# Mamba-2 decay matrices on Trainium2: exponentials taken head by head, with the negated column sums as bias

## Chip, cores and metric

The kernel runs on the 8 cores of one Trainium2 chip, all cores with one program and different data. The metric is the device time of one execution in microseconds (us), which is that of the slowest core; lower is better. A measured value is the median over several executions.

## What is computed

The reference is one block of a language model on an input of 2 rows of 2048 tokens with 256 channels: a bidirectional Mamba-2 layer (forward and reversed, each behind the same normalised input) and an FP6-quantised linear layer, each added to its input. The part that matters here is the chunked state-space product inside each direction. `Ab` is the step size times a negative rate, per token and head; a chunk has 128 tokens and there are 8 heads of 64 channels.

```python
def segsum(a):
    c = jnp.cumsum(a, axis=-1)
    d = c[..., :, None] - c[..., None, :]
    return jnp.where(mask, d, -jnp.inf)        # mask: lower triangle
Acum = jnp.cumsum(Ab, axis=-1)
L = jnp.exp(segsum(Ab))                        # per head, 128 x 128
Yd = einsum('bcln,bcsn,bhcls,bcshp->bclhp', C, B, L, Xd)
states = einsum('bcln,bhcl,bclhp->bchpn', B, exp(Acum[..., -1:] - Acum), Xd)
...
return (Yd + Yo).reshape(b, l, h, p)           # Yo: what the earlier chunks' state adds
```

`L` is the decay matrix: for each head, the exponential of (sum up to token l) minus (sum up to token s), masked to one triangle.

## The kernel before

**Division of the work.** Each core owns 512 tokens of one row (4 chunks) and computes its output in both directions. For the state that reaches its segment it also runs a lighter version over the other three segments of the row. So a core has four stages: loading and normalising (0 to about 25 us), projections, convolutions and step sizes (to about 68 us), the light segments' states (to about 88 us), and 8 chunk steps, n = 0 to 3 forward and 4 to 7 backward (to about 136 us). A tail of output projection and FP6 layer follows.

**Order.** Each engine has its own instruction stream, written out by hand-like lists in `ORDER` (L103 to L160). A word is a step, a function of that name; its n-th occurrence is called with index n, and the stream waits on semaphores inside each step. No engine overtakes itself: a waiting step holds all behind it.

**The decay matrices.** `cumulate` (TensorE, L653) gives running sums, which `take_sums` (VectorE, L965) copies to `cs`: tokens on partitions, one column per chunk, direction and head. `parts` (GpSimd, five steps, L1391) splits `cs` into three bf16 parts, `turn_parts` and `take_parts` turn them to `cT`. `front_e(n)` (TensorE, L729) then builds the exponent for the 8 heads of chunk n, 4 heads in each of two PSUM banks:

- L733 writes the mask, one product 512 columns wide;
- L738 adds the sums along the free axis, four products 128 wide, one for each head, with a column of the selector `selb` as stationary operand;
- L741 adds the negated sums that lie along the partitions, one product 512 wide, with `cT` as stationary and the negated selector as moving operand.

`decays(n)` (ScalarE, L1301) takes each bank through one exponential 128x512 into `ee` (two buffers). It waits until the diagonal product of chunk n-2 is done (`yd_ready`), and a bank can be filled again only after its exponential (`e_taken`). `make_m(n)` (VectorE, L1033) multiplies by the masked C·B products, and `diag_m(n)` (TensorE, L771, 8 products) multiplies by the inputs, on top of `diag_t(n)`, which brings in the skip term. `from_state` and `to_state` (TensorE) carry the state, with `decayed_yo`, `make_y`, `new_state` on VectorE and `decayed_inputs`, `decay_state`, `gate` on GpSimd; `square` and `scale_u` (ScalarE) with `rms_mean` and `rms_pow` (GpSimd) normalise.

**The change of direction.** Chunks 4 to 7 need the backward convolution, which ends in `silu_own(1)` (ScalarE, L1273: a table load and an activation over 128x3072). It stands behind `decays(4)` in ScalarE's list. `front_x(4)`, the first step of TensorE that reads it, follows `diag_m(3)`. The forward counterpart is `silu_own(0)`; it waits for the convolutions' last additions, `tap0_add` on GpSimd (L1425), each of which needs its `tap0_mul` on ScalarE (L1266). Other steps that are spoken of below: `take_lb` (ScalarE, L1278, turned B of a light segment), `take_z` (L1228), `skip` (L1294), `weight_high` (L1182), `turn_xn` (TensorE, L591), `project_x` (L611).

Of the kernel before, what the change touches and what calls it, by code (L numbers as in the profile page):

```python
# [6 lines left out]
ALU = mybir.AluOpType  # L7
# [87 lines left out]
def convs_through(s):  # L95
# [9 lines left out]
        turn_xn turn_xn project_x project_x turn_xn project_x turn_xn project_x project_x project_x project_dt  # L105
        project_x turn_xn turn_xn project_x project_x project_dt project_x turn_xn project_dt turn_lb turn_xn
        project_x turn_xn project_x project_dt project_x project_halo turn_weights project_x turn_lx project_x
        project_x project_x project_x project_x turn_lx project_x project_x turn_lb project_z cumulate
        project_z project_z turn_lx turn_lx light_state light_state turn_lx light_state light_state turn_lx
        project_z turn_lx light_state light_state turn_lx turn_lx light_state light_state turn_lb turn_lx  # L110
# [5 lines left out]
        diag_m turn_u turn_u out_proj out_proj turn_u out_proj turn_qd turn_qd ffn ffn turn_qd turn_qd ffn ffn""",  # L116
    "vector": """
        statistics group_shift statistics group_shift take_lo weight_low take_lo statistics group_shift tap1
        tap2 tap1 tap2 take_lo take_lo statistics tap1 weight_round tap2 weight_round group_shift tap1
        weight_round tap2 tap1 tap0 tap2 statistics tap1 tap1 tap2 group_shift weight_round take_lo take_lo  # L120
        tap1 weight_round tap2 take_lo tap2 weight_round tap0 take_lo tap1 tap1 tap2 tap2 take_lo tap1 take_dt
        own_front abs_dt tap1 soften own_front soften tap2 soften tap1 tap2 soften tap0 tap2 soften tap1
        soften tap2 own_front soften tap1 soften tap1 soften tap2 soften tap2 soften constants soften tap0
        tap1 soften tap2 soften sum_later tap1 sum_later tap2 sum_later sum_later sum_later tap1 sum_later
        tap1 tap2 tap2 take_sums tap0 light_weight weigh weigh weigh weigh tap1 tap2 weigh weigh weigh weigh
        weigh take_state take_parts weigh weigh weigh tap1 tap1 tap1 tap2 tap1 xs_dt take_state tap2 make_m
        xs_dt tap2 tap2 new_state decayed_yo tap0 make_y make_m xs_dt decayed_yo tap1 tap1 new_state make_y
        make_m tap2 tap2 tap0 tap0 decayed_yo xs_dt make_y new_state make_m decayed_yo xs_dt make_y xs_dt
# [54 lines left out]
def bimamba_fp6_kernel(nc, x_light, x_halo, x_own, w_in_t, w_out_t, w_ffn, cblock, out):  # L183
# [5 lines left out]
    with ctx:  # L189
# [14 lines left out]
        selb = sb("selb", [P, 2, W_SEG], BF16)  # L204
# [1375 lines left out]
```

## Time and profile before

| | |
|---|---|
| median of 3 executions | 160.47 us (160.04 to 162.68) |
| the profiled execution | 162.32 us |
| its spans, first to last instruction | 156.4 to 159.8 us; core 5 is the slowest |
| outside the slowest span | 162.32 - 159.8 = 2.5 us |
| busy share on core 5 | TensorE 89%, VectorE 78%, ScalarE 66%, GpSimd 62% |

The profile and all rows are of core 5 unless they name another. In the rows PE is TensorE, DVE VectorE, ACT ScalarE, POOL GpSimd; L with a number is a line of the kernel. Times count from the span's start. Instructions that follow each other overlap in their records, so that the step from start to start, not the duration, is what one adds to a queue.

### The profile page before, as it was taken

The page shows a single profiled execution, that of the slowest core. Times are in us where ns is not written, and L with a number is a line of the kernel's source. Part 1 is how long each engine was busy: PE and PEld are TensorE (multiplying, and loading weights), DVE is VectorE, ACT ScalarE, POOL GpSimd, SP SyncE. Part 2 cuts the span into 40 slices and gives each one's busy share as a digit, 9 for nine tenths or more (in the row PEclk, how much of TensorE's full clock was granted, in tenths as well). Part 3 has the DMA queues.
Part 4 walks back from the last instruction along what each step waited for, and adds up shares of the span by engine and source line. Part 5 has one row for each costly group of instructions (what it writes and reads, how often), then busy time and mean ns, then how long its engine had stood idle before and what let it go on. Part 6 is the DMA issues. An engine that isn't in the chain of part 4 may idle for free.

```text
span 159.8 us, 2704 instructions; the slowest of 8 cores (156.4 to 159.8 us)
## 1 busy us (share of the span) xinstructions
PE 142.3 (89%) x808; PEld 106.1 (66%) x808; DVE 124.1 (78%) x268; ACT 104.6 (66%) x165; POOL 98.5 (62%) x125
## 2 busy tenths in 40 slices
PE   7957499999999979999999999999999999984473
PEld 2335378989887747865656677876976778962341
DVE  1445738999999999939387999997566798499962
ACT  3064927999999999997979972489984522410010
POOL 1664986899754100189353669797897975765251
PEclk9999659999999999999999999999999999999879
DMA  5899920000000000000000000000000000000011
GB/s 141 180 277 314 348 121 4 2 0 2 2 0 0 4 2 0 0 0 0 0 4 0 0 4 0 2 0 4 2 0 0 0 4 0 0 2 0 2 63 68
DMA packets 3262, 6.21 MB, mean 39 GB/s; under 512 B 560, under 2 KB 1840, under 8 KB 3248
## 3 DMA queue, kind: packets, MB, share of 16 engines
q1 hardware_dynamic: 3248, 6.04, 12.5%
q8 instruction: 6, 0.10, 0.2%
q14 instruction: 8, 0.07, 0.1%
HBM read 5.52 MB, written 0.52 MB: 38 GB/s over the span
## 4 chain that ended last, share of the span: by engine, by line
PE 73%; issue 10%; DVE 6%; POOL 6%; ACT 4%; DVEq 0%; POOLq 0%; ACTq 0%
PE bank L574 19%; PE bank L775 9%; PE bank L699 7%; PE bank L827 5%; PE bank L751 4%; PE bank L759 3%; PE bank L600 3%; PE bank L767 2%; PE bank L690 2%; PE bank L738 2%; PE bank L724 2%; PE bank L639 2%; PE bank L741 2%; PE bank L733 2%; PE bank L637 2%
## 5 line engine op out<-in xcount | busy, mean ns | idle before, releaser
L574 PE MATMUL bank<-xnh,wih 128*128 128x512 f32 x42 | 18.8, 448 | 3.7 <-DVE xnl L891 2.0
L1425 POOL TENSOR_TENSOR space_o<-space_o,tap 128x512 f32<-128x512 f32 x11 | 14.5, 1331 | 7.6 <-DVE space_o L983 4.2
L574 PE MATMUL bank<-xnh,wil 128*128 128x512 f32 x42 | 17.3, 412 | 0.0
L574 PE MATMUL bank<-xnl,wih 128*128 128x512 f32 x42 | 17.3, 411 | 0.0
L775 PEld LDWEIGHTS bank<-space_x,space_a 128*128 128x128 f32 x128 | 15.3, 192 | 2.6 <-issue 2.3
L1252 ACT ACTIVATE bank<-bank,cb 128x512 f32<-128x512 f32 x21 | 15.7, 753 | 0.2
L775 PE MATMUL bank<-space_x,space_a 128*128 128x64 f32 x128 | 15.2, 272 | 0.0
L1012 DVE TENSOR_TENSOR space_x<-bank,wl 128x512 f32<-128x512 f32 x12 | 8.2, 689 | 6.9 <-PE bank L699 6.3
L983 DVE SCALAR_TENSOR_TENSOR bank<-space_a,cb,bank 128x512 f32<-128x512 f32 x18 | 13.1, 747 | 0.5 <-ACT bank L1252 0.5
L574 PEld LDWEIGHTS bank<-xnh,wih 128*128 128x128 f32 x42 | 8.5, 202 | 6.5 <-issue 3.0
L1307 ACT ACTIVATE space_a<-bank 128x512 f32<-128x512 f32 x16 | 9.0, 593 | 5.7 <-PE bank L741 5.6
L1425 POOL TENSOR_TENSOR space_b<-space_b,tap 128x512 f32<-128x512 f32 x8 | 10.3, 1294 | 3.8 <-ACT tap L1266 3.8
L699 PE MATMUL bank<-space_x,btl 128*128 128x512 f32 x24 | 11.6, 599 | 0.2 <-DVE st L1020 0.2
L1226 ACT ACTIVATE space_a<-bank 128x512 f32<-128x512 f32 x15 | 8.9, 604 | 4.0 <-PE bank L574 3.9
L1445 POOL TENSOR_TENSOR space_a<-space_a,sz 128x512 f32<-128x512 f32 x8 | 10.6, 1330 | 0.2
L983 DVE SCALAR_TENSOR_TENSOR space_o<-rawo,cb,space_o 128x512 f32<-128x512 f32 x15 | 10.8, 765 | 0.0
L1313 ACT ACTIVATE space_n<-space_a 128x512 f32<-128x512 f32 x8 | 5.0, 626 | 8.7 <-POOL space_a L1445 8.7
L1037 DVE SCALAR_TENSOR_TENSOR space_a<-space_a,bank 128x1024 f32<-128x1024 f32 x8 | 9.7, 1210 | 0.0
L574 PEld LDWEIGHTS bank<-xnl,wih 128*128 128x128 f32 x42 | 8.3, 198 | 2.1
L574 PEld LDWEIGHTS bank<-xnh,wil 128*128 128x128 f32 x42 | 8.5, 202 | 1.3
L1401 POOL CAST pc<-cs 128x64 bf16<-128x64 f32 x1 | 0.2, 237 | 14.7 <-DVE cs L967 14.7
L827 PE MATMUL bank<-tap 128*128 128x512 bf16 x22 | 7.9, 542 | 1.2 <-DVE tap L1169 1.2
(204 smaller groups left out, 419.6 us busy)
## 6 DMA issues: line engine op xcount, KB each, us to landing
space_x<-x_light SPq DMA_DIRECT2D x2, 512.0 KB, 9.2
space_o<-w_in_t SPq DMA_DIRECT2D x2, 384.0 KB, 6.5
cb<-cblock SPq DMA_DIRECT2D x1, 640.0 KB, 10.5
space_x<-x_light SPq DMA_DIRECT2D x2, 256.0 KB, 3.2
space_o<-w_in_t SPq DMA_DIRECT2D x1, 512.0 KB, 8.9
xo<-x_own SPq DMA_DIRECT2D x1, 512.0 KB, 10.8
wo<-w_out_t SPq DMA_DIRECT2D x1, 512.0 KB, 9.6
out<-space_a SPq DMA_DIRECT2D x4, 128.0 KB, 1.8
```

What stands on the lines that cost most here:

```text
L574: done = pe.matmul(place, left[a](kk), right[b](kk), start=(at == 0), stop=(at == len(pairs) - 1))
L699: pe.matmul(state_bank[:], btl[:, s % 2, t, :], xd[:, i % 2, :], start=(t == 0), stop=(t == Q - 1)).then_inc(light_done, 1)
L775: last = pe.matmul(yd_bank[:, h * HD:(h + 1) * HD], ee[:, n % 2, h * P:(h + 1) * P], xd[:, n % 2, h * HD:(h + 1) * HD], start=False, stop= ...
L827: pe.matmul(wide_bank[:], zeros[:, 0:P], zeros, start=True, stop=True)
L983: v.scalar_tensor_tensor(sum_out(k, which), raw_of(k, shift_of(k, which)), tap_weight(k, which), sum_in(k), ALU.mult, ALU.add).then_inc(do ...
L1012: v.tensor_tensor(heads(xd[:, i % 2, :]), heads(x_bank(i)[:]), over_heads(wl[:, i * HEADS:(i + 1) * HEADS]), ALU.mult).then_inc(lx_taken, 1)
L1037: v.scalar_tensor_tensor(heads(ee[:, n % 2, :], P), heads(ee[:, n % 2, :], P), 1.0, g_bank[:, cols].unsqueeze(1).to_broadcast([P, HEADS, P ...
L1226: a.activation(to, proj_bank(k)[:], ACT.Copy).then_inc(x_taken, 1)
L1252: a.activation(proj_bank(k)[:], proj_bank(k)[:], ACT.Identity, scale=tap_weight(k, PAD), bias=c("conv_b", k, 1)).then_inc(act_center_made, 1)
L1307: a.activation(ee[:, n % 2, half * DI:(half + 1) * DI], e_bank(half)[:], ACT.Exp).then_inc(e_taken, 1)
L1425: g_.tensor_tensor(conv_of(k), conv_of(k), tap[:, i % 2, :], ALU.add).then_inc(pool_conv_done, 1)
L1445: g_.tensor_tensor(yy[:, n % 2, :], yy[:, n % 2, :], sz[:, chunk(n), :], ALU.mult).then_inc(gated, 1)
```

## The change

The negated sums are no longer added by TensorE. They go into the exponential as its bias, one value per partition. A bias is the same for all columns of an instruction, so there is one exponential of 128x128 for each head in the place of one of 128x512 for four heads. A GpSimd step `negate` makes the negated copy `ncs` of `cs`. The lists in `ORDER` are written anew for all engines.

```diff
 def front_e(n):
     ...
     for h in range(HEADS // 2):
         i = chunk(n) * HEADS + half * HEADS // 2 + h
-        pe.matmul(e_bank(half)[:, h * P:(h + 1) * P], selb[:, 0, i:i + 1].to_broadcast([P, P]),
-                  cT[:, direction(n), :], start=False, stop=False, skip_group_check=True)
-    lo = chunk(n) * HEADS + half * HEADS // 2
-    pe.matmul(e_bank(half)[:].rearrange("p (h l) -> p h l", l=P), cT[:, direction(n), :],
-              selb[:, 1, lo:lo + HEADS // 2].unsqueeze(2).to_broadcast([P, HEADS // 2, P]),
-              start=False, stop=True, skip_group_check=True).then_inc(e_ready, 1)
+        last = pe.matmul(e_bank(half)[:, h * P:(h + 1) * P], selb[:, i:i + 1].to_broadcast([P, P]),
+                         cT[:, direction(n), :], start=False, stop=(h == HEADS // 2 - 1),
+                         skip_group_check=True)
+    last.then_inc(e_ready, 1)

 def constants(i):
     ...
-    v.tensor_copy(selb[:, 0, :], c("sel")).then_inc(consts_made, 1)
-    v.tensor_scalar(selb[:, 1, :], c("sel"), -1.0, None, ALU.mult).then_inc(consts_made, 1)
+    v.tensor_copy(selb[:], c("sel")).then_inc(consts_made, 1)

 def decays(n):
     ...
+    act.wait_ge(negated, 1)
     for half in range(2):
         act.wait_ge(e_ready, 2 * n + half + 1)
-        a.activation(ee[:, n % 2, half * DI:(half + 1) * DI], e_bank(half)[:], ACT.Exp).then_inc(e_taken, 1)
+        for h in range(HEADS // 2):
+            col = direction(n) * W_SEG + chunk(n) * HEADS + half * HEADS // 2 + h
+            at = half * DI + h * P
+            last = a.activation(ee[:, n % 2, at:at + P], e_bank(half)[:, h * P:(h + 1) * P], ACT.Exp,
+                                bias=ncs[:, col:col + 1])
+        last.then_inc(e_taken, 1)

+def negate(i):
+    pool.wait_ge(sums_taken, 1)
+    g_.tensor_scalar(ncs[:], cs[:], -1.0, None, ALU.mult).then_inc(negated, 1)
```

Of the lists, these stretches matter below. ScalarE, from the second light segment's end to the last exponential:

```diff
-take_z take_z tap0_mul own_back tap0_mul center tap0_mul tap0_mul first_state take_lb
-silu_light tap0_mul tap0_mul tap0_mul take_lb take_z silu_own center center decays skip take_ob center
-tap0_mul decays decays square decays tap0_mul square scale_u scale_u decays silu_own square skip
-take_ob scale_u square decays square decays scale_u decays square ...
+take_z take_z take_x tap0_mul center tap0_mul tap0_mul take_lb own_back tap0_mul first_state
+silu_light tap0_mul silu_own take_lb center take_z center tap0_mul decays skip take_ob decays decays
+center square tap0_mul decays square scale_u tap0_mul scale_u decays silu_own square skip take_ob
+scale_u decays square decays scale_u square decays square ...
```

TensorE, the chunk steps, and its early part:

```diff
-turn_xn turn_xn project_x project_x turn_xn project_x turn_xn project_x project_x project_x project_dt
+turn_xn turn_xn project_x project_x turn_xn turn_xn project_x project_x project_x project_x project_dt
 ...
-turn_lx turn_parts light_state turn_lx light_state front_e turn_ob front_x light_state light_state
-front_e front_x make_g from_state diag_t front_x to_state front_x diag_m front_e from_state diag_t
-to_state diag_m front_e diag_t from_state diag_m front_e to_state front_e diag_t from_state diag_m
-front_x make_g turn_ob front_x front_x from_state diag_t to_state diag_m to_state front_x from_state
-front_e diag_t diag_m front_e diag_t from_state to_state diag_m turn_u from_state diag_t out_proj
-diag_m ...
+light_state turn_lb turn_lx turn_lx turn_ob light_state light_state front_e light_state light_state
+front_x make_g front_x front_x front_e from_state diag_t diag_m to_state front_x front_e diag_t
+from_state diag_m front_e diag_t to_state front_e diag_m from_state to_state front_e diag_t diag_m
+from_state front_x front_x turn_ob from_state make_g front_x diag_t to_state diag_m to_state front_e
+diag_t front_x from_state diag_m to_state front_e from_state diag_t diag_m turn_u from_state diag_t
+out_proj diag_m ...
```

In the early part ScalarE's list now begins `take_hi weight_high take_hi weight_high` (before: `weight_high take_hi weight_high take_hi`). GpSimd's list has `tap0_add parts tap0_add parts negate tap0_add parts parts tap0_add parts` where it had `parts parts tap0_add tap0_add tap0_add tap0_add parts parts tap0_add parts`. On VectorE two `tap1` of the last convolution set come ahead of the last light-segment products, and `constants` comes ahead of the softplus steps.

## Rows read from the trace of the kernel before

**Rows 1.** Cores: span and mean granted TensorE clock of core 0 and core 5.
```profile
core 0: 156.7 us, clock 0.967
...
core 5: 159.8 us, clock 0.968
```
**Rows 2.** Stretches: length, busy PE, PEld, DVE, ACT, POOL, clock, DMA share, GB/s.
```profile
85.00:97.00 12.00, 12.00 (x85) 8.59 (x84) 11.40 (x18) 9.75 (x15) 7.83 (x8) 1.00 0.01 1
97.00:108.00 11.00, 11.00 (x84) 8.20 (x83) 11.00 (x17) 6.45 (x13) 9.77 (x11) 1.00 0.00 1
108.00:122.00 14.00, 14.00 (x98) 10.43 (x97) 9.94 (x14) 11.63 (x16) 12.20 (x14) 1.00 0.01 2
122.00:136.00 14.00, 13.98 (x104) 11.32 (x101) 11.05 (x15) 5.52 (x12) 10.02 (x13) 1.00 0.00 1
```
**Rows 3.** TensorE in order of time, early: start, length, engine, line, operation, idle before.
```profile
18.36 1.09 PE L600 MATMUL bank<-cb,space_x 128*128 128x128 f32 x4 [2.84 <-issue]
...
19.67 0.63 PE L574 MATMUL bank<-xnh,wil 128*128 128x512 f32 x1
...
24.56 0.40 PE L574 MATMUL bank<-xnl,wih 128*128 128x512 f32 x1
```
**Rows 4.** Chain that ended last, half of one front_e: start, length, what.
```profile
96.86 0.22 PE bank L733
97.08 0.22 PE bank L738 x4
97.30 0.22 PE bank L741
```
**Rows 5.** ScalarE's groups by form: count, busy us, mean ns, idle before.
```profile
L1307 ACT ACTIVATE space_a<-bank 128x512 f32<-128x512 f32 x16 | 9.0, 593 | 5.7 <-PE bank L741 5.6
...
L1266 ACT ACTIVATE tap<-space_a,cb 128x512 f32<-128x512 f32 x12 | 8.7, 722 | 0.1
...
L1324 ACT ACTIVATE space_a<-bank 128x512 f32<-128x512 f32 x4 | 2.4, 598 | 7.3 <-PE bank L789 7.3
...
L1329 ACT ACTIVATE space_a<-bank 128x256 f32<-128x256 f32 x4 | 1.5, 383 | 11.2 <-PE bank L805 11.2
...
L1286 ACT ACTIVATE st<-bank,cb 128x512 f32<-128x512 f32 x2 | 1.3, 686 | 0.5 <-PE bank L699 0.5
...
L1219 ACT ACTIVATE rawo<-space_a,cb 128x5 f32<-128x5 f32 x3 | 0.7, 295 | 0.0
```
**Rows 6.** ScalarE in order of time.
```profile
70.92 0.68 ACT L1219 ACTIVATE rawo<-space_a,cb 128x5 f32<-128x5 f32 x3
...
75.01 1.27 ACT L1286 ACTIVATE st<-bank,cb 128x512 f32<-128x512 f32 x2 [0.52 <-PE bank L699]
...
83.01 2.77 ACT L1275 ACTIVATE space_o<-space_o 128x3072 f32<-128x3072 f32 x1
...
88.49 1.09 ACT L1307 ACTIVATE space_a<-bank 128x512 f32<-128x512 f32 x2
...
109.65 2.77 ACT L1275 ACTIVATE space_o<-space_o 128x3072 f32<-128x3072 f32 x1
```
**Rows 7.** GpSimd in order of time.
```profile
67.25 0.24 POOL L1401 CAST pc<-cs 128x64 bf16<-128x64 f32 x1 [14.69 <-DVE cs L967]
...
79.74 2.51 POOL L1425 TENSOR_TENSOR space_o<-space_o,tap 128x512 f32<-128x512 f32 x2 [2.77 <-ACT tap L1266]
```
**Rows 8.** TensorE in order of time: the change of direction, and the last diagonal product.
```profile
112.77 0.61 PE L724 MATMUL bank<-cb,space_o 128*128 128x128 f32 x4
...
134.30 1.89 PE L775 MATMUL bank<-space_x,space_a 128*128 128x64 f32 x16
```
**Rows 9.** VectorE in order of time: the negated selector, and the tail's first steps.
```profile
58.55 0.17 DVE L842 TENSOR_SCALAR selb<-cb 128x32 bf16<-128x32 f32 x1
...
136.23 0.69 DVE L1056 TENSOR_TENSOR space_a<-bank,space_a 128x512 f32<-128x512 f32 x1 [0.25 <-PE bank L775]
...
139.30 0.41 DVE L1088 TENSOR_SCALAR space_b<-space_b,tmv,trs 128x256 f32<-128x256 f32 x1 [1.82 <-POOL trs L1480]
```

More of the change, by code:

```diff
@@ L137 @@
-    "scalar": """
-        weight_high take_hi weight_high take_hi take_x tap0_mul center take_x center exp_alog weight_high
-        tap0_mul take_hi take_hi weight_high take_x take_x center take_x tap0_mul center tap0_mul center
-        take_x light_pad center take_x take_hi center tap0_mul take_x take_hi center silu_light take_hi take_x
-        take_x center take_lb take_hi light_pad center take_x tap0_mul center take_x take_hi center exp_dt
-        take_halo take_x center tap0_mul take_weights tap0_mul take_x center tap0_mul take_x center take_x
-        center take_x tap0_mul take_x center center silu_light take_x center take_x center take_x take_z
-        exp_coef take_z take_z tap0_mul own_back tap0_mul center tap0_mul tap0_mul first_state take_lb
-        silu_light tap0_mul tap0_mul tap0_mul take_lb take_z silu_own center center decays skip take_ob center
-        tap0_mul decays decays square decays tap0_mul square scale_u scale_u decays silu_own square skip
-        take_ob scale_u square decays square decays scale_u decays square take_uT square take_uT take_uT
-        square take_uT take_xdT take_xdT take_xdT take_xdT""",
@@ new lines @@
+        project_x turn_xn project_x turn_xn project_dt project_x project_x turn_xn project_dt turn_xn
+        project_x turn_lb turn_xn project_dt project_x project_halo turn_lx project_x turn_lx turn_weights
+        project_x project_x project_x project_x project_x project_x project_x project_x project_z cumulate
+        project_z project_z turn_lb turn_lx light_state turn_lx light_state light_state turn_lx light_state
+        turn_parts turn_lx turn_lx project_z light_state light_state turn_lx light_state turn_lx turn_lx
@@ new lines @@
+    "scalar": """
+        take_hi weight_high take_hi weight_high take_x tap0_mul center weight_high take_x take_hi center
+        take_hi tap0_mul take_x weight_high center take_x center tap0_mul take_x take_x light_pad exp_alog
+        center center tap0_mul take_x take_hi center take_x take_hi center silu_light take_x take_hi center
+        tap0_mul take_x take_hi tap0_mul center take_hi take_x light_pad take_lb center exp_dt take_x tap0_mul
+        center take_halo take_x tap0_mul center tap0_mul take_x tap0_mul center take_x center tap0_mul take_x
+        center take_x center take_x center silu_light take_x take_x center center take_weights take_z exp_coef
+        take_z take_z take_x tap0_mul center tap0_mul tap0_mul take_lb own_back tap0_mul first_state
+        silu_light tap0_mul silu_own take_lb center take_z center tap0_mul decays skip take_ob decays decays
+        center square tap0_mul decays square scale_u tap0_mul scale_u decays silu_own square skip take_ob
+        scale_u decays square decays scale_u square decays square take_uT square take_uT take_uT square
+        take_uT take_xdT take_xdT take_xdT take_xdT""",
@@ L348, in bimamba_fp6_kernel @@
         dt_summed, later_step = sem("dt_summed"), sem("later_step")
+        negated = sem("negated")
         a_summed, sums_taken, coef_made, wl_made = sem("a_summed"), sem("sums_taken"), sem("coef_made"), sem("wl_made")
@@ L1488, in _ @@
             does = dict(fills=fills, weight_low=weight_low, weight_scale=weight_scale, add_bias=add_bias,
-                        group_rstd=group_rstd, normalise=normalise, parts=parts,
+                        group_rstd=group_rstd, normalise=normalise, parts=parts, negate=negate,
                         pool_center=pool_center, tap0_add=tap0_add, decayed_inputs=decayed_inputs,
```

71 lines of the change are left out of this document (34 added, 37 removed).

## The prediction

> **What bounds the kernel now.** I looked first at the cores, then at busy time by stretches, then at the chain of waits, and last at single engines in order of time. The cores [rows 1] show that the slowest, core 5, is 3.1 us behind core 0. The reader finds the cause in TensorE's early part [rows 3]: after a gap of 2.84 us core 5's projections take 0.63 us apiece, later 0.40, the granted clock having gone to the lower of its two levels (1.2 in place of 2.4 GHz). That is a matter of this execution; from there on the two cores do the same, shifted. So I take the profiled execution, 159.8 us of span and 2.5 us around it, as 162.3, and explain the 1.85 us by which it stands over the median of 160.47 by this stretch. Differences that I work out inside it are taken off the median.
>
> By stretches [rows 2] TensorE has no idle time between 85 and 136 us: 50.98 of 51. This is the stage of the change. But VectorE is nearly as full in its first half (22.4 of the 23 us from 85 to 108), and ScalarE has 33.35 of 51 us. ScalarE's share is what matters: it is the engine that gets the work.
>
> **What is taken from TensorE.** In the chain of waits half a front_e is three equal pieces of 0.22 us [rows 4]: mask, four narrow products, negated sums. The third goes. There are 16 halves: 16 x 0.22 = 3.5 us off an engine that has no slack there. If nothing else held the stage, this would be the gain.
>
> **What ScalarE gets.** Now it has 16 exponentials of 512 columns; a pair takes 1.09 us and one 0.593 [rows 5, 6], so the step from start to start is 0.497, and a chunk costs 0.99 us. After it there are 8 per chunk, of 128 columns with a bias that is read per partition. No row has that form. The price per column comes from two forms that differ in width alone: (598 - 383) / 256 = 0.84 ns [rows 5], so 384 columns fewer are 0.321 us less. Bounds: the exponential as it is, without the operand, gives 0.497 - 0.321 = 0.176 us per step. The nearest row reads a bank, writes the same memory and has one per-partition operand: L1286, where two take 1.27 us and one 0.686 [rows 5, 6], a step of 0.584; less 0.321 it is 0.263. If nothing of its duration overlapped, 0.686 - 0.321 = 0.365. I take 0.263, as that form differs only in width and function, and keep both ends. A chunk then costs 8 x 0.263 = 2.10 us, 1.11 more than now; all eight cost 8.9 us more. ScalarE's idle time in the four stretches is 17.65 us, of which 8.5 lie after 122, where it has little left to do. So up to the change of direction it becomes about as full as TensorE.
>
> One form speaks for a dearer step: with a per-partition operand but from the other memory, three activations of 5 columns take 0.68 us, one 0.295 [rows 5, 6], a step of 0.19, and 123 columns more make 0.30. The Trainium skill ("ScalarE: Activation LUTs", section "What ACT_TABLE_LOAD costs") has an activation with a pointer bias at about 280 ns plus 0.833 ns per column, and an overlap of 93 ns between neighbours; by estimate 0.294 us per step here, against the change, and close to this second row rather than to the first. The slope agrees with the 0.84 ns of the rows.
>
> **The path to the change of direction.** Between the two silu_own activations (the first ends at 85.7, the second begins at 109.65 [rows 6]) ScalarE has 24.0 us, of which 2.25 + 4.55 = 6.8 are idle [rows 2]; so 17.2 us are work. After the change, between the same two:
> - five chunks' exponentials add 5 x 1.11 = 5.55;
> - take_lb, take_z and one tap0_mul move from ahead of silu_own(0) to behind it. The first two are banks taken like the exponential, 0.5 us each; the third is 0.722 less the usual 0.1 overlap [rows 5]. Together 1.6;
> - of the idle time some stays. Going through the new lists with the durations of now, exponentials of chunk 2 wait for their front_e, about 1.5 us; the other waits are filled.
>
> That is 17.2 + 5.55 + 1.6 + 1.5 = 25.85 us. The start is earlier than now: silu_own(0) waits for the last tap0_add on GpSimd. Today two of these run from 79.74 to 82.25, after a wait for ScalarE's products [rows 7], and two ScalarE steps stand between. In the new list one product comes ahead of first_state and the first addition with it, so that only one addition (2.51 / 2 = 1.25 us) follows the last product, which comes about when the first does now, at some 79.2. silu_own(0) then begins at 80.5 and ends 2.77 later [rows 6], at 83.3, against 85.7. So the second silu_own begins at 83.3 + 25.85 = 109.15, 0.5 us earlier than now, and front_x(4), now at 112.77 to 112.9 behind diag_m(3) [rows 8], can begin at 111.9, because diag_m(3), with six shortened front_e behind it, is done by about 110.5. The gain there is 1.0 us, not the 2.6 of six chunks' products: ScalarE eats the difference.
>
> **Behind it.** From front_x(4) to the last diag_m's end (112.8 to 136.0) TensorE works 23.2 us. Two front_e stand in this part, 4 halves, 0.88 us less. The exponentials of chunk 5 come out at about 119.5, when TensorE wants the bank for front_e(6); those of chunk 7 are needed some 5 us after they are there. So this 0.88 counts in full: together 1.9 us at the last diag_m.
>
> **The rest.** The tail hangs on make_y(7), at 136.23, and the first rounding at 139.30 [rows 9]; it is the same work in a slightly other order and moves along: 0, bounds -0.5 to +0.5. GpSimd's negate is a 128x64 operation like the cast of 0.24 us [rows 7], and it comes where this engine has just waited 14.69 us; the exponentials need its result some 18 us later: 0; were it to stand in a full queue, 0.24. VectorE loses one selector copy of 0.17 us at most [rows 9]: 0. In the early lists ScalarE's first take_hi goes ahead of weight_high, and turn_xn goes ahead of a project_x. TensorE waits there anyway [rows 3], and what comes out by 25 us is the same set of steps: 0, bounds -0.5 to +0.5, apart from the clock, a rival below.
>
> Sum: 160.47 - 1.0 - 0.88 = 158.6 us; on the profiled execution 162.3 - 1.9 = 160.4. It is 1.2% less; a measurement of this kernel can tell about 2% from no change.
>
> **Rivals.**
> 1. *ScalarE binds nowhere.* Price 0.176 or so, or more overlap than in L1286. TensorE then gives back all: 160.47 - 3.5 = 157.0. For it: in the row of today's exponentials half of the idle time (5.6 us) is ScalarE waiting for TensorE [rows 5]. Against it: VectorE is full up to 108 [rows 2], and the form with the operand costs 0.087 us more per step in the nearest row.
> 2. *The dearer step, 0.30.* Forty exponentials up to the change of direction cost 40 x 0.037 = 1.5 us more, of which about 0.6 falls into the wait that was left. front_x(4) begins 0.9 later, and the gain is 1.0 us: 159.5. It is also the case that the Trainium skill's page on ScalarE, named above, stands for.
> 3. *The other side: decays becomes the bound, and slower.* With 0.365, 40 x 0.102 = 4.1 us more, 1.5 of it into the idle time: silu_own(1) ends 2.1 us later than now, front_x(4) begins 1.6 later, less 0.88, and front_e(6) now waits 0.9 for its bank: 1.6 slower, 162.1. It decides from a step of about 0.335, where 48 steps have eaten 1.9 + 1.5 us. For it: each bank is handed over only after its fourth exponential. Against it: no pair in ScalarE's rows fails to overlap.
> 4. *The clock.* The new early order lets TensorE wait for the second turn_xn with project_x unissued, which lengthens the gap of 2.84 us; if then every execution has a core that goes to 1.2 GHz, as core 5 here, the slowest loses about 2 us of which 1.9 come back: 160.4. Against: core 0 did the same steps at the full clock in that stretch.
> That the change doesn't do what it says I see no way for: the products are gone from the code.
>
> **Chances.** Forecast 0.42, rival 1 0.16, rival 2 0.20, rival 3 0.12, rival 4 0.10. Below 157.3 (2% faster) lies most of rival 1 (0.12) and the good side of the forecast (0.10): 0.22. Above 163.7 lies the far end of rival 3 and a mishap of the orders: 0.06. The rest, 0.72, is within 2%. The range takes rival 1 with the tail's good bound, 156.4, and rival 3, 162.0.
>
> **What would show it.** Right: activations of 128 columns at L1307's successor with a step of 0.25 to 0.28 us; ScalarE with under 2 us of idle time between the two silu_own; TensorE waiting at front_x(4) for it; silu_own(1) about half a microsecond earlier. Wrong: TensorE without a gap from 85 to the last diag_m, and that 3 us earlier (rival 1); a step of 0.30 or more, and the silu later than now (rivals 2 and 3); projections of 0.63 us on several cores (rival 4); a change that stands already before 80 us, which none of this has.

## Result and profile after

| | before | after |
|---|---|---|
| median of 4 executions each, same chip | 160.51 us (160.04 to 162.68) | 164.64 us (163.99 to 180.92) |
| ratio, 95% interval | | 1.0216 [1.0154, 1.0278] |
| the profiled execution | 162.32 us | 164.89 us |
| its spans | 156.4 to 159.8 us | 157.8 to 162.6 us |

The change makes the kernel slower, by 4.1 us. The forecast was 158.6, its range ended at 162.0. (The 180.92 is a disturbed execution and not in the ratio.)

The cores come first, as before [rows 1].

```profile
core 0: 157.9 us, clock 0.966
core 1: 161.7 us, clock 0.947
core 2: 162.2 us, clock 0.947
core 3: 158.3 us, clock 0.966
core 4: 157.8 us, clock 0.968
core 5: 162.6 us, clock 0.948
core 6: 158.8 us, clock 0.957
core 7: 158.9 us, clock 0.968
```

There are two groups. Cores 1, 2 and 5 take about 4 us longer than the others, at a lower mean clock. So there are two questions: what happened to these three, and why the other cores aren't faster than before either.

**The slow cores.** Stretches of 2 us, first of core 5, then of core 4 (columns as in [rows 2]; the clock is the third value from the end):

```profile
42.00:44.00 2.00, 2.00 (x15) 1.86 (x15) 2.00 (x5) 1.98 (x4) 2.00 (x3) 1.00 0.00 0
44.00:46.00 2.00, 2.00 (x10) 1.77 (x9) 1.97 (x13) 1.34 (x4) 0.48 (x1) 0.53 0.03 8
46.00:48.00 2.00, 2.00 (x8) 1.81 (x9) 2.00 (x3) 1.37 (x4) 1.28 (x1) 0.50 0.00 0
48.00:50.00 2.00, 2.00 (x7) 1.51 (x7) 0.52 (x2) 0.31 (x1) 0.00 (x0) 0.50 0.00 0
50.00:52.00 2.00, 2.00 (x12) 1.82 (x11) 0.64 (x1) 2.00 (x4) 0.96 (x1) 0.76 0.00 0
```
```profile
44.00:46.00 2.00, 2.00 (x14) 1.69 (x14) 2.00 (x9) 2.00 (x5) 0.43 (x1) 1.00 0.00 0
46.00:48.00 2.00, 2.00 (x15) 1.66 (x13) 2.00 (x5) 2.00 (x7) 1.39 (x2) 1.00 0.00 0
```

On core 5 TensorE's granted clock drops to half, the lower of its levels (1.2 in place of 2.4 GHz), from 44 to 51 us, amid the projections; VectorE and ScalarE then run dry (0.52 and 0.31 of 2 us). `cumulate` begins at 67.50 there and at 62.65 on core 4, 4.85 us apart, and the spans are 4.8 apart: nothing is caught up later. Not all of this is the clock's: the last `project_dt`, just ahead of the fall, already begins 1.13 us later on core 5 (41.26) than on core 4 (40.13). Core 7 shows the price by itself. It does the same steps 0.17 us ahead of core 5 and keeps its clock there. The first row of each pair is the beginning of this `project_dt`, the second that of `cumulate`; core 5, then core 7:

```profile
41.26 0.25 PE L640 MATMUL bank<-wdt,xnh 128*128 128x16 f32 x1
...
67.50 0.36 PE L661 MATMUL bank<-asb,cb 128*128 128x96 f32 x2
```
```profile
41.09 0.25 PE L640 MATMUL bank<-wdt,xnh 128*128 128x16 f32 x1
...
63.60 0.36 PE L661 MATMUL bank<-asb,cb 128*128 128x96 f32 x2
```

So the fall costs 3.90 - 0.17 = 3.7 us; for core 2 beside core 6 and core 1 beside core 3, each the nearest in time, it comes to 3.5. No core of the kernel before falls in this stretch. What TensorE did just ahead of it on core 5, in order of time:

```profile
42.82 0.26 PE L640 MATMUL bank<-wdt,xnh 128*128 128x16 f32 x1
42.93 0.25 PE L642 MATMUL bank<-wdt,xnl 128*128 128x8 f32 x1
...
43.82 0.39 PE L577 MATMUL bank<-xnh,wih 128*128 128x512 f32 x1
44.05 0.56 PE L577 MATMUL bank<-xnh,wil 128*128 128x512 f32 x1
44.41 0.63 PE L577 MATMUL bank<-xnl,wih 128*128 128x512 f32 x1
```

TensorE is hardly ever idle here: from 36.65 to 43.04 it does two `project_dt` (each 8 products of 16 columns and 8 of 8), transposes and one `project_x`, with 0.12 us of idle time in all. In the kernel before the same two `project_dt` have two `project_x` between them. Core 7 does the same steps and keeps its clock, so chance has a part; in the two other executions of the ratio the cores 3 us or more behind the fastest are others, 1 and 4 in one and 7 in the other. The Trainium skill ("TensorE: Matmul & The Clock Gate", section "Part 1: The HAM clock gate") says that the throttled state is the default, that activity releases it, and that the point at which it changes varies, as the timer behind it is free-running. The trace agrees as to the chance: three cores of eight with one program. It also shows the fall with next to no idle time ahead of it.

**The other cores.** Times on core 4, which in both kernels has no fall of the clock between 19 us and the last `diag_m`, beginning with ScalarE after:

```profile
78.48 2.77 ACT L1275 ACTIVATE space_o<-space_o 128x3072 f32<-128x3072 f32 x1 [1.44 <-POOL space_o L1435]
...
85.95 2.17 ACT L1311 ACTIVATE space_a<-bank,ncs 128x128 f32<-128x128 f32 x8
...
107.86 2.76 ACT L1275 ACTIVATE space_o<-space_o 128x3072 f32<-128x3072 f32 x1
```

On the page of core 5 the exponentials are one group, the answer to L1307 in [rows 5]:

```profile
L1311 ACT ACTIVATE space_a<-bank,ncs 128x128 f32<-128x128 f32 x64 | 17.6, 400 | 3.0 <-PE bank L741 2.9
```

Eight exponentials take 2.17 us and one takes 0.400, so the step is (2.17 - 0.40) / 7 = 0.253 us. TensorE in the kernel before, core 4: `diag_m(3)`, `front_x(4)`, `diag_m(4)` and `diag_m(7)`:

```profile
108.44 1.93 PE L775 MATMUL bank<-space_x,space_a 128*128 128x64 f32 x16
110.21 0.61 PE L724 MATMUL bank<-cb,space_o 128*128 128x128 f32 x4
...
115.01 1.89 PE L775 MATMUL bank<-space_x,space_a 128*128 128x64 f32 x16
...
131.76 1.89 PE L775 MATMUL bank<-space_x,space_a 128*128 128x64 f32 x16
```

And after:

```profile
99.69 0.63 PE L768 MATMUL bank<-cb,dx 128*128 128x128 f32 x4 [0.54 <-DVE space_a L1056]
...
104.18 1.10 PE L752 MATMUL bank<-st,space_o 128*128 128x512 f32 x2 [0.34 <-DVE st L1046]
...
108.19 1.97 PE L776 MATMUL bank<-space_x,space_a 128*128 128x64 f32 x16 [0.50 <-DVE space_a L1037]
110.00 1.08 PE L752 MATMUL bank<-st,space_o 128*128 128x512 f32 x2
110.91 1.04 PE L727 MATMUL bank<-cb,space_o 128*128 128x128 f32 x8
...
115.71 1.90 PE L776 MATMUL bank<-space_x,space_a 128*128 128x64 f32 x16
...
131.59 1.89 PE L776 MATMUL bank<-space_x,space_a 128*128 128x64 f32 x16
```

TensorE, which had no idle time, now waits three times for VectorE, 1.38 us, so `diag_m(3)` begins only 0.25 earlier. Then `from_state(3)`, which stood ahead of `diag_m(3)`, comes behind it (110.00), and `front_x(4)` begins 0.70 later than before. From `diag_m(4)` to `diag_m(7)` it is 15.88 us where it was 16.75. The same stretches as in [rows 2], core 4:

```profile
85.00:97.00 12.00, 12.00 (x85) 8.67 (x84) 12.00 (x18) 10.18 (x31) 7.43 (x7) 1.00 0.01 1
97.00:108.00 11.00, 9.79 (x72) 6.80 (x71) 10.90 (x16) 10.29 (x28) 10.10 (x10) 1.00 0.00 1
```

VectorE has 22.90 of the 23 us. At the end the last `tail_out` begins at 155.22, before at 154.60. Counted from `cumulate` that is 92.57 us where it was 91.99; the medians over all eight cores are 92.5 and 92.0. So behind `cumulate` the change loses about half a microsecond, and the rest of the 4.1 us lies ahead of it.

### The profile page after: what moved, and what is told of

Read it like the earlier page. It is cut to its first block, busy times and chain, and to the rows that moved or that the text cites. A ratio compares the mean times of both kernels' runs of the same rounds, so it can differ in the third digit from the quotient of the medians.

```text
span 162.6 us, 2726 instructions; the slowest of 8 cores (157.8 to 162.6 us)
## 1 busy us (share of the span) xinstructions
PE 143.9 (88%) x792; PEld 106.4 (65%) x792; DVE 126.8 (78%) x267; ACT 112.8 (69%) x213; POOL 100.5 (62%) x126
## 4 chain that ended last, share of the span: by engine, by line
issue 17%; DVE 15%; POOL 15%; PE 12%; ACT 5%; DVEq 0%; POOLq 0%; ACTq 0%
DVE space_o L983 4%; PE bank L577 4%; POOL space_a L1455 3%; POOL space_o L1435 3%; DVE space_a L1037 2%; PE bank L776 2%; DVE bank L983 2%; POOL trs L1490 2%; POOL space_a L1495 2%; ACT tap L1266 1%; ACT space_o L1271 1%; POOL space_n L1449 1%; PE bank L752 1%; PE bank L814 1%; PE bank L760 1%
## 5 line engine op out<-in xcount | busy, mean ns | idle before, releaser
L1311 ACT ACTIVATE space_a<-bank,ncs 128x128 f32<-128x128 f32 x64 | 17.6, 400 | 3.0 <-PE bank L741 2.9
L577 PE MATMUL bank<-xnh,wil 128*128 128x512 f32 x42 | 17.8, 423 | 0.0
L1226 ACT ACTIVATE space_a<-bank 128x512 f32<-128x512 f32 x15 | 8.8, 595 | 6.7 <-PE bank L577 6.7
L983 DVE SCALAR_TENSOR_TENSOR space_o<-rawo,cb,space_o 128x512 f32<-128x512 f32 x15 | 11.8, 813 | 0.5 <-POOL space_o L1427 0.5
L1455 POOL TENSOR_TENSOR space_a<-space_a,sz 128x512 f32<-128x512 f32 x8 | 11.1, 1382 | 1.8 <-DVE space_a L1056 1.8
L1199 ACT ACTIVATE xnh<-bank 128x512 fp32r<-128x512 f32 x8 | 4.8, 600 | 8.7 <-PE bank L603 8.7
L1335 ACT ACTIVATE space_a<-bank 128x256 f32<-128x256 f32 x4 | 1.5, 385 | 11.9 <-PE bank L806 11.9
```

Of the source, the lines that this page charges most:

```text
L577: done = pe.matmul(place, left[a](kk), right[b](kk), start=(at == 0), stop=(at == len(pairs) - 1))
L983: v.scalar_tensor_tensor(sum_out(k, which), raw_of(k, shift_of(k, which)), tap_weight(k, which), sum_in(k), ALU.mult, ALU.add).then_inc(do ...
L1199: a.activation(xnh[:, g % 2, :, t0 * P:(t0 + 2) * P], turn_bank(i)[:].rearrange("p (k t) -> p k t", k=KD), ACT.Copy).then_inc(hi_taken, 1)
L1226: a.activation(to, proj_bank(k)[:], ACT.Copy).then_inc(x_taken, 1)
L1311: last = a.activation(ee[:, n % 2, at:at + P], e_bank(half)[:, h * P:(h + 1) * P], ACT.Exp, bias=ncs[:, col:col + 1])
L1455: g_.tensor_tensor(yy[:, n % 2, :], yy[:, n % 2, :], sz[:, chunk(n), :], ALU.mult).then_inc(gated, 1)
```

## Experiments

Theory when they began: (A) the new early lists bring the lower clock, some 3.5 us of the 4.1; (B) ScalarE's exponentials eat what TensorE gains. The rival to B that came up on the way: (C) VectorE is the next bound. Every kernel was timed beside the kernel before on its chip; ratios are to that. The table gives, for one core without a fall of the clock between its `cumulate` and its `diag_m(7)`, the beginning of each step in us, counted from that `cumulate`; so early differences drop out.

| kernel | core | silu_own(1) | diag_m(3) | diag_m(4) | diag_m(7) | last tail_out | ratio |
|---|---|---|---|---|---|---|---|
| before | 4 | 44.47 | 45.83 | 52.40 | 69.15 | 91.99 | 1 |
| after | 4 | 45.21 | 45.54 | 53.06 | 68.94 | 92.57 | 1.0216 |
| e1 old lists | 6 | 46.63 | 47.13 | 54.30 | 72.12 | 94.99 | 1.0256 |
| e2 new lists, old code | 0 | 44.97 | 46.11 | 53.63 | 70.21 | 94.62 | 1.0414 |
| e3 early lists old | 4 | 46.02 | 46.35 | 53.86 | 69.75 | 93.32 | 1.0055 |
| e5 e3, wide, two products | 0 | 45.05 | 46.35 | 53.87 | 69.74 | 93.30 | 1.0041 |
| e6 e3, narrow, three | 0 | 46.91 | 46.91 | 54.58 | 71.16 | 95.08 | 1.0194 |
| e7 e3, wide, three | 1 | 45.81 | 46.89 | 54.41 | 70.99 | 95.05 | 1.0128 |
| e8 e3, old tail | 4 | 45.99 | 46.31 | 53.83 | 69.72 | 92.88 | 1.0044 |
| e9 e3, short taps | 4 | 45.41 | 45.38 | 53.08 | 68.97 | 92.84 | 0.9985 |
| e10 e5, short taps | 1 | 44.00 | 45.06 | 52.58 | 68.46 | 92.11 | 0.9958 |
| e11 before, short taps | 4 | 44.49 | 45.84 | 52.38 | 69.11 | 92.40 | 0.9979 |
| e12 late narrow | 1 | 44.49 | 45.84 | 52.40 | 70.23 | 93.24 | 1.0121 |
| e13 e12, scale_u first | 4 | 44.47 | 45.82 | 52.39 | 68.98 | 91.99 | 0.9983 |
| e14 e13, new order late | 3 | 44.49 | 45.84 | 52.42 | 69.55 | 92.37 | 1.0080 |

### The clock and the lists: e1 to e4, e17, e15, e16

**e1** has the changed code with all lists as before.

```diff
-ORDER = {...}   # after
+ORDER = {...}   # before, with negate behind the second parts in "gpsimd"
```

> The new exponentials with the lists of before on all engines; GpSimd's negate stands behind the second of the five parts steps. Theory A (the time was lost by the lists: in the stretch around 36 to 44 us TensorE has mostly narrow products and transposes, and some cores then go to 1.2 GHz): no core below 1.0 of the granted clock between 44 and 52 us, all spans within 156.5 to 159, time 159 to 161 us. Theory B (the change itself costs: ScalarE's 64 exponentials hold the stage up): no clock loss either, but the last diagonal product 2 us or more later behind the running sums than before (69.1 us), time 162 to 165.

165.63 us against 161.96, ratio 1.0256 [1.0201, 1.0312]. No core falls at 44 us, yet `diag_m(7)` is 2.97 us later than before. TensorE now waits where it never did; core 6:

```profile
106.74 0.38 PE L731 MATMUL bank<-negmask,identb 128*128 128x512 bf16 x1 [1.09 <-ACT space_a L1306]
...
126.61 0.63 PE L763 MATMUL bank<-cb,dx 128*128 128x128 f32 x4 [1.68 <-DVE space_a L1051]
```

The first is `front_e` waiting for a bank that the exponentials still hold; the second is a chain that e12 takes apart. In the old order the exponentials do cost, about 3 us. Cores 0, 2 and 4 lose their clock at 127 us, behind the second wait, and their `diag_m(7)` comes another 1.7 us later; this takes the time above what theory B expected.

**e2** is the reverse, the code of before with the new lists (negate left out).

> The lists of after with the code of before: the third product of each front_e and the 16 wide exponentials are back, negate is left out. Theory A: the clock falls on some of the cores between 44 and 52 us as in the changed kernel, spans there about 161 to 163, time 163 to 166. Theory B: no such cores, time 159 to 161.

168.36 us, ratio 1.0414 [1.0350, 1.0478]. The lower clock at 44 us comes back with the lists alone, in the profiled execution on one core, core 6:

```profile
44.00:46.00 2.00, 2.00 (x10) 1.80 (x9) 1.99 (x13) 1.32 (x4) 0.32 (x1) 0.50 0.03 8
46.00:48.00 2.00, 2.00 (x8) 1.71 (x8) 2.00 (x3) 1.20 (x4) 1.28 (x1) 0.50 0.00 0
```

**e3** takes the changed code and keeps the old lists up to `project_z(2)` on TensorE, `take_sums` on VectorE, `tap0_mul(10)` on ScalarE and the last `parts` on GpSimd; from there on the new ones.

> The changed kernel, with the lists of before up to the running sums and their three parts (the first 67 us or so), and its own from there on. Theory A: the clock stays, all spans 155.5 to 158.5, the last diagonal product 67 to 68.5 us behind the running sums (before 69.1, after 68.95), time 157.5 to 160. Theory B: like the changed kernel without its clock loss at best, the last diagonal product at 69 to 70, time 161 to 163.

162.64 us against 161.96, ratio 1.0055 [1.0014, 1.0095]. No core falls at 44 us. So the early lists carry the larger part of the loss; but without them about half a per cent of loss is left, and the gain that theory A expected (157.5 to 160) doesn't come. (About 0.8 us of it is the seam: `silu_own(0)` begins 16.67 us behind `cumulate` where it is 15.83 after the whole change.)

**e4** moves one `project_dt` apart from the other.

```diff
-... project_dt project_x project_halo ...
+... project_x project_dt project_halo ...
```

> The changed kernel with one pair exchanged in TensorE's list: the last project_dt (32 narrow products) stands behind project_x 11 (6 wide ones), not ahead of it, as it did before. Theory A in its narrow form (two project_dt with only one project_x between them and the next are what lets the clock fall): no core below 1.0 between 44 and 52 us in any run, all spans 157.5 to 159, time 160 to 161.5. If the clock falls for another reason: some cores at 161 to 163 again, time 163 to 165.

164.66 us, ratio 1.0179 [1.0121, 1.0237]. The fall remains on cores 2, 5, 6 and 7, only later and shorter (3.4 us, between 45.7 and 50.4). That narrow form of the theory fell. (A `project_dt` is 16 narrow products, not 32 as the expectation has it.)

**e17** keeps all new lists and adds wide products between and behind the two `project_dt`.

```diff
 def products(...):
+    for _ in range(again):      # 6 for project_x(10) and project_x(11)
+        pe.matmul(place, left[0](0), right[0](0), start=True, stop=False, skip_group_check=True)
```

> The changed kernel with all its lists, and the first product of project_x(10) and project_x(11) issued seven times in place of once: 12 wide products more (512 columns, 0.23 us each, 2.8 us of TensorE) between and behind the last two project_dt, which change no result. Theory (the narrow products of two project_dt with few wide ones between them bring the lower clock): no core shows it at 44 to 52 us; every core is 1.5 to 2.8 us later than the undisturbed ones of the changed kernel, ratio 1.010 to 1.020. Rival (the wide products are not what is missing): the clock falls on some cores, ratio 1.030 or more.

164.75 us against 160.61, ratio 1.0242 [1.0185, 1.0300]. In the profiled execution no core falls from 44 to 52 us any more; the shortest span, on core 0, is 160.4, 2.6 over the 157.8 of the changed kernel, about the 2.8 that was put in. The expected ratio was too low, since two cores now fell at 28 us. So with these 12 products the clock held in that stretch on all eight cores. They also move all that follows, so this doesn't isolate what in the order brings the fall.

**e15** gives back TensorE's early list alone, **e16** keeps TensorE's new one and gives back the three others.

> The changed kernel with TensorE's list alone as before up to the projections' end; the other engines keep their new early lists. Theory (the order in TensorE's own list makes its clock fall at 44 to 50 us): no core shows the lower clock there, and the ratio is as with all early lists old, 1.003 to 1.010. Rival (it is the arrival of what the other engines feed): the clock falls on some cores, 1.015 or more.

> The reverse: the changed kernel with the old early lists on VectorE, ScalarE and GpSimd and only TensorE's list new. Theory (TensorE's order): the clock falls at 44 to 50 us on some cores and the ratio is 1.015 or more. Rival (the other engines' lists): no core falls, 1.003 to 1.010.

1.0332 [1.0287, 1.0376] and 1.0602 [1.0547, 1.0657]. In e15 three cores fall, from 51 to 55 us, and six at 27 to 29; in e16 five fall, the first at 43, the last back at 58. But the mixed lists bring waits of their own: ahead of the falls TensorE of core 3 waits 1.67 us for ScalarE in e15 and 1.77 us for VectorE in e16. So these two don't say which engine's list is to blame.

### The exponentials or VectorE: e5 to e7, e9 to e11

**e5**, **e6** and **e7** complete e3 to a square: exponentials narrow or wide, products two or three. In e5 the negated sums are left out.

```diff
 # e5 and e7, decays
-    for h in range(HEADS // 2): ... a.activation(ee[...], e_bank(half)[:, h * P:(h + 1) * P], ACT.Exp, bias=ncs[...])
+    a.activation(ee[:, n % 2, half * DI:(half + 1) * DI], e_bank(half)[:], ACT.Exp)
 # e6 and e7, front_e: the third product as before; e6, negate
-    g_.tensor_scalar(ncs[:], cs[:], -1.0, None, ALU.mult)
+    g_.tensor_scalar(ncs[:], cs[:], 0.0, None, ALU.mult)
```

> As the changed kernel with the old early lists, but each bank goes through one exponential of 512 columns without a bias; the third product stays away, so the negated sums are left out of the exponent. Theory (the exponentials on ScalarE hold back the second silu_own and eat what TensorE gives): five chunks' exponentials before silu_own(1) are 5 x 1.1 us cheaper, so front_x(4) comes 2 to 4 us earlier, and the ratio to the kernel before is 0.975 to 0.99. Rival (the new order of the chunk stage itself, or VectorE, holds it; the exponentials hide): the ratio stays at 1.00 to 1.007 as with the narrow exponentials.

> As the changed kernel with the old early lists, but TensorE adds the negated sums again by its third product, and the narrow exponentials read a bias column that is zero: ScalarE's price without TensorE's gain. Theory (ScalarE is the bound up to the change of direction, TensorE after it): of 16 x 0.22 = 3.5 us only the part that TensorE was bound by comes back, 1 to 2.5 us over 162.6, ratio 1.010 to 1.022. Rival 1 (TensorE bound everywhere): all 3.5 us, 1.026 or more. Rival 2 (ScalarE bound everywhere): 1.0055, no difference.

> The computation of the kernel before (third product, wide exponentials), with the lists of the changed kernel from the projections' end on and the old early lists. Theory: the new lists of the chunk stage are made for a short front_e; with the long one TensorE holds them up, by what the undisturbed cores showed with all new lists, 2.5 to 3 us: ratio 1.014 to 1.022. Rival (the new lists are as good for the old code once TensorE keeps its clock): 0.995 to 1.007.

Against 161.25: 161.61, 164.46 and 163.50 us, ratios 1.0041 [0.9995, 1.0087], 1.0194 [1.0144, 1.0244] and 1.0128 [1.0090, 1.0166]. With e3 this reads: in the new order the narrow exponentials cost nothing (`diag_m(7)` at 69.75 and 69.74), although `silu_own(1)` comes 0.97 us earlier with the wide ones. The third product costs 1.4 us (69.75 to 71.16) and 1.25 (69.74 to 70.99). Theory B fell for the new order. (The ratio of e6 lies where its expectation put it, but by luck: ScalarE as the bound, from which it was worked out, is what e5 refutes.) TensorE's waits are those of the changed kernel in e5 too, and all three name VectorE; core 0:

```profile
100.51 0.63 PE L763 MATMUL bank<-cb,dx 128*128 128x128 f32 x4 [0.55 <-DVE space_a L1051]
...
105.00 1.10 PE L747 MATMUL bank<-st,space_o 128*128 128x512 f32 x2 [0.34 <-DVE st L1041]
...
109.02 1.97 PE L771 MATMUL bank<-space_x,space_a 128*128 128x64 f32 x16 [0.50 <-DVE space_a L1032]
```

e7 also shows the price of the new order by itself: with the old code in it, `diag_m(7)` is 70.99 - 69.15 = 1.84 us later than in the old order, 0.8 of that the seam.

So VectorE was relieved: **e9** is e3, **e10** is e5 and **e11** the kernel before, each with `tap1`, `tap2` and `tap0` of the backward convolution on 64 columns of 512 (the rest of its sums is left out, and in e10 the negated sums as in e5).

```diff
 def one_tap(k, which, before, done):
+    w = 64 if k >= IN_BANK else SEG
-    v.scalar_tensor_tensor(sum_out(k, which), raw_of(...), tap_weight(k, which), sum_in(k), ...)
+    v.scalar_tensor_tensor(sum_out(k, which)[:, 0:w], raw_of(...)[:, 0:w], tap_weight(k, which), sum_in(k)[:, 0:w], ...)
```

> As the changed kernel with the old early lists, but VectorE's tap1, tap2 and tap0 of the backward convolution (15 instructions) cover 64 columns in place of 512; the rest of that convolution's sums is left out. Theory (VectorE, full from 84 to 108 us, sets make_m(3) and so diag_m(3); ScalarE's silu_own(1), whose end coincides with front_x(4), stands right behind as a second bound): with narrow exponentials diag_m(3) comes 1 to 1.5 us earlier, front_x(4) only by what silu_own(1) allows, 0.3 to 0.6 us; ratio 1.000 to 1.004. Rival (VectorE is the only bound): 1.5 us or more, ratio 0.996 or less. Second rival (VectorE doesn't bind): no difference, 1.005.

> The same shortened taps, with one exponential of 512 columns per bank and no bias (negated sums left out). Both bounds are then eased: by the theory front_x(4) comes 1.5 to 2.5 us earlier than with either alone, ratio 0.988 to 0.995. Rival (something else holds the stage, as the order or the state's chain): as with the short taps alone, 1.000 or more.

> The kernel before with the same shortened taps. If TensorE was its bound throughout, as its 50.98 busy of 51 us say, nothing is won: ratio 0.998 to 1.002. If VectorE was as much its bound up to 108 us, 0.5 to 1.5 us: 0.990 to 0.997.

Against 161.17: ratios 0.9985 [0.9949, 1.0022], 0.9958 [0.9907, 1.0008] and 0.9979 [0.9934, 1.0023]. The medians of these runs spread more than they differ, so the table tells more. In the kernel before, nothing moves (`diag_m(3)` 45.83 to 45.84, `diag_m(4)` 52.40 to 52.38): TensorE was the bound there, as its row said. In the changed kernel's order `diag_m(3)` comes 0.97 us earlier and `diag_m(4)` 0.78; with wide exponentials both 1.29. VectorE is what held the new order, and the exponentials stand right behind it, at about half a microsecond (53.08 against 52.58).

### The tail: e8

e8 is e3 with the old order of VectorE and GpSimd behind the last `decayed_yo` and `add_bias(0)`.

> The changed kernel with the old early lists and also the old order of VectorE and GpSimd behind the last decayed_yo. Theory (the new order of the tail costs what the undisturbed cores show between the last diag_m and the end, 23.6 in place of 22.9 us): 0.5 to 0.7 us less than with the new tail, ratio 0.999 to 1.003. Rival (the longer tail follows from the chunk stage, as make_u and x2_sum come late, whatever their order): no difference, 1.005.

162.00 us against 161.25, ratio 1.0044 [1.0006, 1.0083]: not to be told from e3's 1.0055. On core 4 `diag_m(7)` to the last `tail_out` takes 23.16 us, with the new order (e3) 23.57, in the kernel before 22.84. The eight cores of each run spread by some 0.5 us, but the medians, 23.2, 23.7 and 22.9, say the same: half of the tail's loss or a little more is the order.

### The change for the last chunks alone: e12 to e14

If TensorE alone binds behind the change of direction, the change should pay there. **e12** is the kernel before with two products and narrow exponentials for chunks 6 and 7 only.

```diff
 # front_e
+    if n < 6: ...third product...
 # decays
+    if n < 6: ...one exponential of 512 columns, as before...
```

> The kernel before, with its lists (and negate in GpSimd's), where only chunks 6 and 7 take the change: two products and eight exponentials; chunks 0 to 5 as before. Theory (behind the change of direction TensorE alone is the bound and ScalarE has room): 4 x 0.22 = 0.88 us less at the last diag_m and as much at the end, ratio 0.993 to 0.996. Rival (the later exponentials hold make_m(6) or make_m(7) up): 1.000 to 1.006.

163.07 us against 161.17, ratio 1.0121 [1.0082, 1.0161], the other way. Up to `diag_m(4)` all is as before; then, on core 1, ScalarE and TensorE:

```profile
120.28 2.15 ACT L1314 ACTIVATE space_a<-bank,ncs 128x128 f32<-128x128 f32 x8
122.28 0.77 ACT L1327 ACTIVATE space_b<-space_a,rr 128x512 f32<-128x512 f32 x1
```
```profile
124.78 0.63 PE L767 MATMUL bank<-cb,dx 128*128 128x128 f32 x4 [1.68 <-DVE space_a L1056]
```

`scale_u(3)` stands behind the eight exponentials and is 1.05 us later for them, counted from `cumulate`. VectorE's `decayed_yo(5)` (not 6, as the next expectation has it) writes the buffer that `scale_u(3)` reads and waits 3.30 us for it (2.21 before); `make_y`, its PSUM bank and so `diag_t(6)` on TensorE follow. ScalarE had room, yet a longer step pushed back what stands behind it in the queue. It is the second wait of e1, to the hundredth. On four cores the clock fell at 124 us after it.

**e13** swaps two words of ScalarE's list.

```diff
-... square decays scale_u decays ...   # decays(6) scale_u(3) decays(7)
+... square scale_u decays decays ...
```

> As the late narrow one (chunks 6 and 7 take the change, the rest as the kernel before), with one swap in ScalarE's list: scale_u(3) goes ahead of decays(6). Theory (the late narrow one lost because scale_u stood behind eight exponentials, and decayed_yo(6) on VectorE, make_y and diag_t(6) behind it waited): TensorE's wait of 1.68 us at diag_t(6) goes, and the 0.88 us of the products come through: ratio 0.993 to 0.997. Rival (the exponentials of chunk 6 hold make_m(6) up all the same): 1.003 or more.

161.71 us against 161.97, ratio 0.9983 [0.9947, 1.0018]. The 1.68 us wait is gone, so this cause is shown; the gain is 0.17 us at `diag_m(7)`, not 0.88. Most of the rest went into new waits, 0.58 us, for the banks that chunk 6's exponentials hold (core 4):

```profile
122.45 0.38 PE L731 MATMUL bank<-negmask,identb 128*128 128x512 bf16 x1 [0.24 <-ACT space_a L1314]
...
123.40 0.39 PE L731 MATMUL bank<-negmask,identb 128*128 128x512 bf16 x1 [0.34 <-ACT space_a L1314]
```

**e14** also takes TensorE's order behind `diag_m(4)` from the changed kernel.

> As the late narrow one with scale_u first, and TensorE's list behind diag_m(4) in the order of the changed kernel: front_e(6) ahead of front_x and from_state, to_state ahead of front_e(7). Theory (with the swap alone front_e(7) waited 0.24 and 0.34 us for the banks that chunk 6's exponentials still held): these waits go, diag_m(4) to diag_m(7) takes 15.9 us as in the changed kernel where it took 16.75 before, and the end comes 0.7 to 0.9 us earlier: ratio 0.993 to 0.997. Rival (the rest of the chain, as VectorE's make_y and GpSimd's gate, takes it up): 0.998 to 1.002.

162.36 us against 160.61, ratio 1.0080 [1.0041, 1.0119]; neither the theory nor its rival. `to_state`, moved ahead of `front_e(7)`, now waits for GpSimd (core 3, TensorE, then GpSimd's `decayed_inputs` that it reads):

```profile
123.01 1.10 PE L759 MATMUL bank<-space_x,bto 128*128 128x512 f32 x2 [1.17 <-issue]
```
```profile
121.86 1.04 POOL L1445 TENSOR_TENSOR space_x<-space_x,coef 128x512 f32<-128x512 f32 x1
```

The trace names no releaser, but the product begins 0.11 us after that instruction's end. On three cores (1, 6 and 7) the clock then fell, at 123 to 127 us. None of these versions beats the kernel before by more than can be measured; e13 is level with it.

## Why the prediction was wrong

**The clock, the step that failed.** Rival 4 placed the danger at the second `turn_xn`, near 18 us, priced it at 160.4, and gave it 0.10; the early lists were otherwise costed at 0, within 0.5. The clock did cost the time, but at 44 us, where neither the rows quoted nor the text looked, and 3.5 to 3.7 us on each core that it struck, not 2. Behind `cumulate` the kernel lost 0.5 us at the median of the cores, 0.6 on core 4. The other 3.5 of the 4.1 us lie ahead of it: the slowest of eight sets the time, and in the executions compared it stood at 161.8 to 162.6 us while most cores stood near 158. e2 shows the fall with the lists alone, e3 shows it gone with the old ones, e17 shows it gone with the new lists and 12 more wide products. Which engine's list is to blame stays open. Of the prediction's own signs of being wrong, "a change that stands already before 80 us" came true; the 0.06 for "a mishap of the orders" covered the time that was measured, without a mechanism.

**The exponential's price was right.** 0.263 us per step, measured 0.253. (384 columns at 0.84 ns are 0.3225 us, not 0.321, which changes nothing here; and the 5.6 us that rival 1 calls half of ScalarE's idle time are a third of the 17.65.) The estimate worked out from the Trainium skill ("ScalarE: Activation LUTs", section "What ACT_TABLE_LOAD costs"), 0.294, was further off; the nearest row of the trace was the better guide. Rivals 2 and 3, by a dearer step, fall with it.

**The path to the change of direction was wrong by 1.7 us.** `front_x(4)` was to come 1.0 us earlier and came 0.70 later.
- `silu_own(0)` was to begin 2.5 us earlier: it began 1.96 earlier (80.44 to 78.48). The two `silu_own` were to stand 28.65 us apart, and stood 29.38 (26.64 before). So the second was 0.78 later, not 0.5 earlier. Of ScalarE's idle time between them 2.9 us stayed where 1.5 were forecast.
- That wasn't what bound, though: in e5 it came 0.97 earlier, and nothing moved. What bound was the sentence on `diag_m(3)`, "with six shortened front_e behind it, is done by about 110.5", 2.3 us earlier than on that core before. It began 0.25 earlier, and `from_state(3)`, which the new list puts between it and `front_x(4)`, was left out of the reckoning. The prediction read that VectorE is "nearly as full in its first half (22.4 of the 23 us)" and then let ScalarE alone eat the gain. An engine with 0.6 us of room in 23 can let through about that much of a gain on its neighbour, as long as its own work stays the same; 0.25 came. e9 to e11 show that VectorE is what held it: it doesn't bind before the change, and does after it. TensorE's waits name it too, while none stands at `front_x(4)`, where the prediction looked for one.

**Behind it the step was right.** 0.88 us were forecast from `front_x(4)` to the last `diag_m`, and 0.87 came; the same between `diag_m(4)` and `diag_m(7)`, 16.75 - 15.88. That this hung on the new lists shows in e1, where the second stretch takes 17.82 us, and in e12 to e14.

**The tail** was costed at 0, within 0.5: `diag_m(7)` to the last `tail_out` takes 23.63 us where it took 22.84, 0.79 more. e8 puts about half of that on the new order; the rest stays open. With this the account of core 4 closes: a gain of 1.9 forecast, less 1.7 on the path and 0.8 in the tail, is the loss of 0.6 that was measured there.

**The lists as a cost.** The prediction walked through the new lists as if they only carried the change. They are a part of it with a price: the old lists with the new code lose 3 us at `diag_m(7)` (e1), the new lists with the old code 1.1 (e2), and both together are 0.2 faster. The new order buys back what the exponentials would cost and gives the products' gain for it.

## What to carry to other kernels

Where one engine is full and its neighbour is at 97%, work taken from the first gains little more than what the second has left (here 0.25 us of 2.6 came through); say which engine is next and work out the gain from its room. A longer step on an engine with idle time still delays what stands behind it in that queue (1.05 us in e12), so look for what stands behind it and who reads that, or who waits to overwrite it. And where a change rewrites the order of a part that it doesn't touch, that part has to be costed too, the clock included: on eight cores it is enough that some of them lose it.

## What was not expected of the hardware

TensorE's clock fell on three of eight cores with 0.12 us of idle time in the 6.4 us ahead, which held mostly narrow products (8 and 16 columns) and transposes; core 7, with the same steps 0.17 us ahead of core 5, kept it. After waits of 1.68 us (e1 and e12) and 1.17 us (e14) in a busy stage it fell on three, four and three cores of eight. A core that lost it at 44 us lost 3.5 to 3.7 us by it, and caught up nothing until the end.
